# Gated delta-rule sandwich on 8 cores: another order of all engines, the second join level on 128 padded rows, x in two transfers

### What is the reference?

```python
# per layer: x = x + layernorm(attn(layernorm(x))); x = x + layernorm(ffn(layernorm(x)))
qkvz = (h @ W_qkvz).reshape(b, s, 16, 512)            # q, k, v, z of 16 heads of 128
q, k, v = silu(conv4(q)), silu(conv4(k)), silu(conv4(v))    # causal, 4 taps, per channel
beta, g = sigmoid(b_gate), -exp(A_log) * softplus(a + dt_bias)
gc = cumsum(g)
inv = inverse(I + strict_lower(k_beta @ k.T * decay))  # the reference uses chunks of 64
u, w = inv @ v_beta, inv @ (k_beta * exp(gc))
v_new = u - w @ S
out = (q * exp(gc)) @ S + (q @ k.T * decay) @ v_new;  S = S * exp(g_last) + k_dec.T @ v_new
y = (rmsnorm(out) * silu(z)) @ W_out
# ffn: ternary weights of scale mean(|W|); down(silu(up(x)) * gate(x))
```

### What does the change do?

x is loaded as two halves, one issued by SyncE and one by ScalarE, and each half's statistics are taken when it has landed. The level-1 products contract over all 128 rows: the lower half of X and of the new tile Y1 is filled with zeros by GpSimd, each product has one unit per 64 columns, and evictions, lifts and transposes are of one piece instead of two. All five engines have another order.

```diff
 "scalar":
-        xnT gates proj.K.0 proj.K.1 proj.K.2 at.0 at.1 gcb.0 at.2 proj.K.3 at.3 gcb.1 gcb.2 proj.K.4 gcb.3
-        silu_set silu.K.0 proj.K.5 proj.K.6 silu.K.1 ...
+        xnT gates proj.K.0 proj.K.1 proj.K.2 at.0 at.1 gcb.0 gcb.1 gcb.2 proj.K.3 at.2 proj.K.4 at.3 proj.K.5
+        gcb.3 silu_set silu.K.0 proj.K.6 silu.K.1 ...
 "tensor":
-        ... LM.0.0 LM.0.1 MY.0.0 MY.0.1 kq.0 vT.0.0 qT.2 vT.0.1 kq.1 LM.1.0
-        LM.1.1 LM.0.2 LM.0.3 MY.1.0 MY.1.1 MY.0.2 MY.0.3 kq.2 vT.1.0 LM.1.2 LM.1.3 vT.1.1 MY.1.2 vT.2.0 ye.0
-        vT.2.1 ye.1 MY.1.3 qT.3 kq.3 total st.0 ...
+        ... LM.0.0 LM.0.1 MY.0.0 MY.0.1 qT.2 vT.0.0 vT.0.1 kq.0 kq.1 LM.0.2
+        LM.0.3 LM.1.0 LM.1.1 MY.1.0 MY.0.2 MY.0.3 MY.1.1 kq.2 vT.1.0 LM.1.2 LM.1.3 vT.1.1 MY.1.2 MY.1.3 vT.2.0
+        ye.0 ye.1 kq.3 qT.3 vT.2.1 total st.0 ...
 "gpsimd":
-        clear fours rows.0 rows.1 rows.2 rows.3 preset masks.0 masks.1 masks.2 masks.3 consts proj.Q.0 ...
-        ... kroot.0 proj.Q.7 place.0 kp.0 lift.0 lift.1 kp.1 kp.2 kroot.1 place.1 kp.3
+        clear fours rows.0 rows.1 rows.2 rows.3 consts pad masks.0 masks.1 preset masks.2 masks.3 proj.Q.0 ...
+        ... proj.Q.7 kroot.0 kroot.1 lift.0 lift.1 kp.0 kp.1 kp.2 place.0 place.1 kp.3
 "sync":
-        small load.K.0 load.K.1 load.K.2 load.K.3 load.Q.0 wo.0 load.Q.1 load.Q.2 wo.1 load.Q.3 load.V.0 ...
+        load.K.0 load.K.1 small load.K.2 load.K.3 load.Q.0 load.Q.1 ... load.Z.3 wo.0 wo.1 ffn.0 ...
...
-            sp.dma_start(x_sb[:], x.rearrange("(a p) d -> p a d", p=P)).then_inc(x_loaded, 16)
+            sp.dma_start(x_sb[:, 0], x[0:P]).then_inc(x_loaded[0], 16)
+            act.dma_start(x_sb[:, 1], x[P:T]).then_inc(x_loaded[1], 16)
...
+                elif name == "pad":
+                    pool.memset(X[P // 2:], 0.0).then_inc(padded, 1)
+                    pool.memset(Y[1][P // 2:], 0.0).then_inc(padded, 1)
...
-                    for u in range(UG):
-                        side = half_of(u % 2)
-                        dst = ps[side, u // 2 * (P // 2):(u // 2 + 1) * (P // 2)]
-                        if name == "LM":
-                            ins = pe.matmul(dst, Lneg[high, g, u, low], M[high, g, u, high], start=True, stop=True)
-                        else:
-                            ins = pe.matmul(dst, X[side, g, u, :], Y1[side, g, u // 2, :], start=True, stop=True)
+                    each(step, lambda u: [(l_g[:, u, low], m_g[:, u, high])], P // 2, UG)      # LM, level 1
+                    each(step, lambda u: [(x_g[:, u, :], y_g[:, u, :])], P // 2, UG)           # MY, level 1
...
-                    ps = filled(step).rearrange("p a b -> p (a b)")[:, 0:HG * P // 2]
-                    act.activation(Y1[:, g].rearrange("p m c -> p (m c)"), ps, ACT.Copy).then_inc(y_made[1], 1)
+                    act.activation(Y[1][0:P // 2, g % 2], by_unit(step)[0:P // 2], ACT.Copy).then_inc(y_made[1], 1)
...
-                    act.activation(m_g[:, :, 0, P // 2:], ps[half_of(0)], ACT.Copy)
-                    act.activation(m_g[:, :, 1, P // 2:], ps[half_of(1)], ACT.Copy).then_inc(m_made[1], 1)
+                    act.activation(M[0:P // 2, g, :, P // 2:], by_unit(step)[0:P // 2], ACT.Copy).then_inc(m_made[1], 1)
...
-            layer_norm(lambda a: x_sb[:, a, :], lambda a: xn[:, a, :], 2, ln_step, 0, 1).then_inc(xn_ready, 1)
+            for a in range(2):
+                dve.wait_ge(x_loaded[a], 16)
+                dve.bn_stats(stats[:, a, :], x_sb[:, a, :]).then_inc(ln_step, 1)
...
-                    for side in range(2):
-                        to = P // 2 * side + BLK
...
-                        ins = dve.transpose(x_g, m_g)
+                    dve.transpose(X[BLK:2 * BLK, g, :, 0:BLK], M[0:BLK, g, :, BLK:2 * BLK]).then_inc(x_made[0], 1)
```

More of the change, by code:

```diff
@@ L37 @@
     "tensor": """
[L38 to L42, removed]
@@ L43 @@
-        LM.1.1 LM.0.2 LM.0.3 MY.1.0 MY.1.1 MY.0.2 MY.0.3 kq.2 vT.1.0 LM.1.2 LM.1.3 vT.1.1 MY.1.2 vT.2.0 ye.0
-        vT.2.1 ye.1 MY.1.3 qT.3 kq.3 total st.0 st.1 kS.0 ye.2 eg.3 kS.1 vT.3.0 vT.3.1 yo.0 yo.1 o.0 o.1 ye.3
-        st.2 st.3 kS.2 kS.3 oT.0 oT.1 yo.2 yo.3 o.2 o.3 out.0 oT.2 out.1 oT.3 out.2 out.3""",
-    "scalar": """
-        xnT gates proj.K.0 proj.K.1 proj.K.2 at.0 at.1 gcb.0 at.2 proj.K.3 at.3 gcb.1 gcb.2 proj.K.4 gcb.3
[L48 to L57, removed]
@@ new lines @@
+        ba proj.K.0 gc proj.K.1 proj.K.2 at.0 gcb.0 at.1 at.2 gcb.1 gcb.2 proj.K.3 at.3 proj.K.4 gcb.3 proj.K.5
+        proj.K.6 proj.K.7 proj.Q.0 kT.0 kU.0 gram.0.0 proj.Q.1 kU.1 gram.0.1 kT.1 gram.1.0 gram.1.1 kT.2
+        gram.2.0 kT.3 kU.2 kU.3 gram.2.1 proj.Q.2 proj.Q.3 gram.3.0 gram.3.1 proj.Q.4 proj.Q.5 proj.Q.6 eg.0
+        eg.1 eg.2 proj.Q.7 proj.V.0 proj.V.1 proj.V.2 proj.V.3 proj.V.4 proj.V.5 proj.V.6 proj.V.7 qT.0 qT.1
+        proj.Z.0 proj.Z.1 proj.Z.2 proj.Z.3 LM.0.0 LM.0.1 MY.0.0 MY.0.1 qT.2 vT.0.0 vT.0.1 kq.0 kq.1 LM.0.2
@@ new lines @@
+        LM.0.3 LM.1.0 LM.1.1 MY.1.0 MY.0.2 MY.0.3 MY.1.1 kq.2 vT.1.0 LM.1.2 LM.1.3 vT.1.1 MY.1.2 MY.1.3 vT.2.0
+        ye.0 ye.1 kq.3 qT.3 vT.2.1 total st.0 st.1 ye.2 kS.0 eg.3 kS.1 yo.0 vT.3.0 yo.1 vT.3.1 o.0 o.1 ye.3 st.2
+        st.3 kS.2 kS.3 oT.0 oT.1 yo.2 yo.3 o.2 o.3 out.0 oT.2 out.1 oT.3 out.2 out.3""",
+    "scalar": """
+        xnT gates proj.K.0 proj.K.1 proj.K.2 at.0 at.1 gcb.0 gcb.1 gcb.2 proj.K.3 at.2 proj.K.4 at.3 proj.K.5
+        gcb.3 silu_set silu.K.0 proj.K.6 silu.K.1 silu.K.2 silu.K.3 proj.K.7 silu.K.4 proj.Q.0 kT.0 kC.0 kU.0
+        proj.Q.1 kU.1 kT.1 silu.K.5 silu.K.6 kC.1 silu.K.7 kC.2 kT.2 kU.2 kT.3 kU.3 proj.Q.2 proj.Q.3 proj.Q.4
+        kC.3 proj.Q.5 xp pack.3.0 proj.Q.6 exp_set eg.0 kroot.0 proj.Q.7 proj.V.0 silu_set silu.Q.0 silu.Q.1
+        proj.V.1 proj.V.2 proj.V.3 silu.Q.2 silu.Q.3 exp_set kroot.1 tap.2.0 tap.2.1 proj.V.4 proj.V.5 eg.1
+        proj.V.6 eg.2 egl qT.0 silu_set tap.2.2 tap.2.3 tap.2.4 proj.V.7 z.0 z.1 tap.2.5 tap.2.6 tap.2.7 z.2 z.3
+        qT.1 place.3 LM.0.0 LM.0.1 silu.Q.4 silu.Q.5 silu.Q.6 silu.Q.7 place.2 MY.0.0 silu.V.0 silu.V.1 MY.0.1
+        qT.2 wsum.0 vT.0.0 vT.0.1 LM.0.2 LM.1.0 LM.0.3 LM.1.1 wsum.1 MY.1.0 MY.0.2 silu.V.2 silu.V.3 silu.V.4
+        MY.0.3 vT.1.0 LM.1.2 LM.1.3 MY.1.1 silu.V.5 wsum.2 vT.1.1 MY.1.2 MY.1.3 vT.2.0 vT.2.1 silu.V.6 st.0 qT.3
+        st.1 silu.V.7 exp_set eg.3 yo.0 vT.3.0 yo.1 vT.3.1 o.0 fac.0 o.1 fac.1 st.2 st.3 yo.2 yo.3 oT.0 oT.1 o.2
+        fac.2 o.3 fac.3 oT.2 oT.3""",
@@ L60 @@
         gram.0.0 gram.0.1 knorm.1 gram.1.0 gram.1.1 knorm.2 gram.2.0 gram.2.1 knorm.3 gram.3.0 gram.3.1 pack.3.1
[L61 to L64, removed]
+        pack.3.3 blocks sub.0.31 flip.1 flip.0 proj.V.0 proj.V.1 proj.V.2 kq.0 kq.1 YX.0.0 YX.0.1 proj.V.3
+        proj.V.4 proj.V.5 YX.0.2 YX.0.3 kq.2 proj.V.6 proj.V.7 ye.0 ye.1 kq.3 total below.0 ye.2 kS.0 kS.1
+        digits.0 fac.0 ye.3 fac.1 o.0 o.1 kS.2 kS.3 below.1 digits.1 fac.2 o.2 fac.3 o.3 below.2 digits.2""",
     "gpsimd": """
-        clear fours rows.0 rows.1 rows.2 rows.3 preset masks.0 masks.1 masks.2 masks.3 consts proj.Q.0
+        clear fours rows.0 rows.1 rows.2 rows.3 consts pad masks.0 masks.1 preset masks.2 masks.3 proj.Q.0
         proj.Q.1 pack.0.0 pack.0.1 pack.0.2 pack.0.3 pack.1.0 pack.1.1 pack.1.2 pack.1.3 pack.2.0 pack.2.1
-        pack.2.2 pack.2.3 pack.3.2 proj.Q.2 proj.Q.3 proj.Q.4 proj.Q.5 proj.Q.6 kroot.0 proj.Q.7 place.0 kp.0
-        lift.0 lift.1 kp.1 kp.2 kroot.1 place.1 kp.3""",
+        pack.2.2 pack.2.3 pack.3.2 proj.Q.2 proj.Q.3 proj.Q.4 proj.Q.5 proj.Q.6 proj.Q.7 kroot.0 kroot.1 lift.0
+        lift.1 kp.0 kp.1 kp.2 place.0 place.1 kp.3""",
     "sync": """
-        small load.K.0 load.K.1 load.K.2 load.K.3 load.Q.0 wo.0 load.Q.1 load.Q.2 wo.1 load.Q.3 load.V.0
-        load.V.1 load.V.2 load.V.3 load.Z.0 load.Z.1 load.Z.2 load.Z.3 ffn.0 ffn.1 ffn.2 wo.2 wo.3""",
+        load.K.0 load.K.1 small load.K.2 load.K.3 load.Q.0 load.Q.1 load.Q.2 load.Q.3 load.V.0 load.V.1 load.V.2
+        load.V.3 load.Z.0 load.Z.1 load.Z.2 load.Z.3 wo.0 wo.1 ffn.0 ffn.1 ffn.2 wo.2 wo.3""",
 }
@@ L208, in sandwich @@
         X = sb("X", [P, NG, UG, P // 2])
-        Y0, Y1 = sb("Y0", [P, 2, UG, P // 2]), sb("Y1", [P, NG, HG, P // 2])
+        Y = [sb("Y0", [P, 2, UG, P // 2]), sb("Y1", [P, 2, UG, P // 2])]
         lb = sb("lb", [P, BLK, BLK])
@@ L269, in sandwich @@
         xp = pair[:].rearrange("p (r c) -> p r c", r=BLK)
-        x_loaded, small_loaded = sem("x_loaded"), sem("small_loaded")
+        x_loaded, small_loaded = [sem(f"x_loaded{a}") for a in range(2)], sem("small_loaded")
         ffn_loaded = [sem(f"ffn_loaded{i}") for i in range(3)]
@@ L298, in sandwich @@
         inv_step, xp_ready = sem("inv_step"), sem("xp_ready")
-        gathered, turned_blocks, flipped, m_cleared = [sem(f"gathered_{name}") for name in ("pool", "dve", "act")], sem("turned_blocks"), sem("flipped"), sem("m_cleared")
```

(97 more changed lines are left out.)

### Where does the old version spend its time?

One profiled execution on the slowest core, in us unless ns is written; L12 is line 12 of the kernel. 1 busy time (PEld: TensorE's weight loads), 2 busy tenths in 40 slices (PEclk: granted clock), 3 DMA queues, 4 the chain that ended last, 5 costly groups with the idle time before them and its releaser, 6 DMA issues.

```text
span 149.0 us, 3325 instructions; the slowest of 8 cores (147.5 to 149.0 us)
## 1 busy us (share of the span) xinstructions
PE 134.9 (91%) x1084; PEld 118.8 (80%) x1084; DVE 121.4 (82%) x365; ACT 115.3 (77%) x347; POOL 75.1 (50%) x124
## 2 busy tenths in 40 slices
PE   7899999798999999999559999779999999999990
PEld 7878786597998888843159999579999999888980
DVE  0637998899699999999999579999469698497663
ACT  3134799999996569999999999999788955721981
POOL 7743999459988999999970490840011000000000
PEclk9999999999999999999985699968999999999999
DMA  3792762733103755451008980000044000000000
GB/s 113 166 310 84 225 204 24 265 138 67 74 4 141 165 177 170 129 156 56 0 0 284 235 328 7 0 4 0 2 133 154 1 0 4 0 0 0 4 0 35
DMA packets 3888, 14.38 MB, mean 97 GB/s; under 512 B 416, under 2 KB 928, under 8 KB 3488
## 3 DMA queue, kind: packets, MB, share of 16 engines
q1 hardware_dynamic: 3872, 14.17, 31.3%
HBM read 14.04 MB, written 0.13 MB: 95 GB/s over the span
## 4 chain that ended last, share of the span: by engine, by line
PE 47%; ACT 36%; DVE 9%; issue 4%; DMA 2%; DVEq 0%; ACTq 0%
PE work L636 9%; PE proj L602 8%; PE pair L636 8%; DVE chan_k L361 5%; PE proj L820 5%; ACT chan_v L907 4%; PE proj L636 4%; ACT L1046 3%; PE work L654 3%; ACT ffn_low L1111 2%; DMA x_sb<-in_x 2%; ACT chan_k L907 2%; ACT raw_v L919 2%; ACT L1048 2%; ACT Lneg L1002 2%
## 5 line engine op out<-in xcount | busy, mean ns | idle before, releaser
L602 PE MATMUL proj<-yo,w_raw 128*128 128x256 f32 (+1 forms) x192 | 37.8, 348 | 1.5 <-DVE chan_k L361 1.4
L602 PEld LDWEIGHTS proj<-yo,w_raw 128*128 128x128 f32 x192 | 31.4, 190 | 6.0 <-DVE chan_k L361 2.4
L361 DVE SCALAR_TENSOR_TENSOR chan_v<-raw_v,small,chan_v 128x255 f32<-128x255 f32 (+2 forms) x48 | 23.0, 551 | 0.1
L361 DVE SCALAR_TENSOR_TENSOR chan_k<-proj,small,chan_k 128x255 f32<-128x255 f32 (+2 forms) x48 | 19.0, 474 | 1.2 <-ACT chan_k L907 1.1
L479 POOL TENSOR_TENSOR chan_q<-chan_q,eg 128x512 f32<-128x512 f32 x4 | 7.5, 1876 | 23.5 <-PE pair L654 12.5
L456 POOL TENSOR_TENSOR chan_q<-chan_q,shifted 128x256 f32<-128x256 f32 x24 | 17.6, 733 | 1.9
L451 POOL TENSOR_TENSOR shifted<-raw_q,small 128x256 f32<-128x256 f32 x24 | 14.9, 622 | 0.0
L1172 DVE TENSOR_TENSOR pair<-prod,pair 128x110 f32<-128x110 f32 (+30 forms) x56 | 12.2, 260 | 0.2
L1167 DVE TENSOR_TENSOR prod<-lb,pair 128x110 f32<-128x110 f32 (+30 forms) x56 | 12.0, 251 | 0.3
L907 ACT ACTIVATE chan_k<-proj,small 128x256 f32<-128x256 f32 x16 | 6.6, 472 | 3.6 <-PE proj L602 3.6
L602 PE MATMUL proj<-w_raw,yo 128*128 128x512 f32 x16 | 7.6, 605 | 1.3 <-ACT zs L1057 1.1
(11 more groups left out here) (297 smaller groups left out, 381.7 us busy)
## 6 DMA issues: line engine op xcount, KB each, us to landing
w_raw<-in_w_pieces SPq DMA_DIRECT2D x16, 512.0 KB, 4.3
ffn_raw<-in_w_ffn SPq DMA_DIRECT2D x3, 1024.0 KB, 11.2
w_o<-in_w_out SPq DMA_DIRECT2D x4, 512.0 KB, 4.8
x_sb<-in_x SPq DMA_DIRECT2D x1, 256.0 KB, 3.5
small<-in_small SPq DMA_DIRECT2D x1, 144.5 KB, 3.2
out<-x_sb SPq DMA_DIRECT2D x1, 128.0 KB, 1.7
```

The lines of the kernel that those rows point to most:

```text
L361: engine.scalar_tensor_tensor(out=acc, in0=src, scalar=w_conv[:, s, h, TAPS - 1 - back:TAPS - back], in1=acc, op0=ALU.mult, op1=ALU.add).t ...
L602: ins = pe.matmul(ps, a, b, start=(i == 0), stop=(i == len(terms) - 1))
```

### How fast was the old version?

| what | value |
| --- | --- |
| median time, 3 runs | 150.72 us (150.44 to 150.99) |
| profiled execution: its own time | 150.7 us |
| its span, slowest core (all cores) | 149.0 us (147.5 to 149.0) |
| TensorE busy | 134.9 us, 91% |
| VectorE busy | 121.4 us, 82% |
| ScalarE busy | 115.3 us, 77% |
| GpSimd busy | 75.1 us, 50% |

### What was expected?

VectorE sets the end to about 83 us, ScalarE and TensorE are nearly full from 80 to 97, then TensorE is the chain. 150.7 - 0.3 - 0.7 + 0.1 + 0.8 = 150.6, less 0.4: 150.2 us, range 148.3 to 152.3.

### Did it help?

Change in run time: +2.4%.

The changed kernel takes 154.21 us (median of 4 runs, 153.97 to 154.51) against 150.66 us: ratio 1.0237, 95% interval 1.0216 to 1.0258. It is slower by 3.55 us and lies 1.9 us above the predicted range.

What follows compares the result with a forecast made beforehand.

Steps and rivals of the forecast that it cites:

- the start: VectorE's wait for x: two halves land sooner and first statistics overlap the second; 0.3 us gained, though `small` stands behind 1 MB.
- the slower end: Near 152.4 us if TensorE, from 80 to 90 us, hides none of eight join steps and `small` lands late; slower 0.37.
- K taps: VectorE's idle 0.73 us at 27.21, waiting for ScalarE's first tap, should go by the new scalar order: 0.7 us gained.
- Joins: Eight second-level steps cost TensorE about 0.4 us more each; six hide in idle time, two behind 97 us lose 0.8 us.
- The evictions: ScalarE in the joins: LM grows from 0.38 to about 0.58 us, MY shrinks from two copies to one; about 0.1 us.
- The rest of the reordering: Lifts ahead of kp.0, LM.0.2 and LM.0.3 ahead of LM.1.0, two w_o pieces out of the early stream: 0.4 us gained.
- Direction: Sign for the whole kernel: 150.2 us against 150.7; faster 0.45, within 0.3% 0.18, slower 0.37.

### Why was the prediction wrong?

**The main cause.** The load of `small` (144.5 KB: the tap weights, W_ba, the gate constants) was moved behind two weight pieces of 512 KB. On the slowest core it landed 7.9 us after its issue instead of 3.2 us, at about 10 us, and the first product that reads it (W_ba, the head of the gate chain) waited 1.4 to 3.2 us on the eight cores. With this load alone put back the changed kernel was at 1.0024 of the kernel before instead of 1.0237, and with this load alone moved in the kernel before, that kernel was at 1.0328. Nothing else of the change comes near: the changed code under the old orders was at 0.998. With the late load the rest of the change gave back 0.9% (1.0328 less 1.0237): on the slowest core the part behind VectorE's substitution (the inversion of the diagonal blocks) took 73.2 us, where it took 74.9 to 75.3 us on the slowest three with the load alone moved.

**The step that failed: the start.** The prediction saw that `small` would stand behind 1 MB and booked the start as 0.3 us gained all the same. It priced the earlier x and gave the later `small` no term; a late landing stood only among the conditions of the slower end. A lower bound was in the trace of the kernel before: between 5 and 10 us its slowest core moved 292 GB/s, and by that rate the 1 MB ahead of `small` takes 3.6 us. The slack was just that (`small` landed at 4.5 us, the first product that reads it ran at 8.14 us), and an earlier x takes from it, so a wait was likely. The landing in fact moved by 5.6 us, 0.9 us by the later issue and 4.7 us by the longer way from issue to landing. On the slowest core the first tap of the convolution on VectorE came 4.63 us later, not 0.3 us earlier.

**What was not seen: the clock.** While TensorE waits for `small` it is idle; after that, five of the eight cores had a mean granted clock of 0.50 to 0.69 between 10 and 15 us (0.50 is the whole stretch at the 1.2 GHz level), where all cores had 1.00 before. On the slowest, the stretch from the W_ba product to the first tap grew from 6.1 to 8.76 us. Nine more products of ones by ones, issued only to keep TensorE busy, cut the wait to 1.28 us or less, kept the clock at 1.00 on all cores and took the time from 154.2 us (ratio 1.0237) to 153.0 us (1.016). So about 1.2 us of the loss is the clock, and about 2.0 us the late landing itself. This is the pattern of the Trainium skill, "TensorE: Matmul & The Clock Gate", section "HAM oscillation — how this bites in real kernels": a wait for a DMA ahead of a burst of products brings the array back to the lower clock, and the burst starts cold. The trace agrees in part. On two cores the first projection ran wholly at the lower level and took 3.76 us instead of 1.97 us, and on three more it took 2.81 to 3.66 us; but one core waited 3.08 us and kept its full clock, and another waited 1.37 us and lost it. What decides between the cores is open.

**The order of loads.** The sixteen engines that carry a queue's transfers were full (DMA share 0.98 from 5 to 10 us on the slowest core), and `small` waited for what was issued ahead of it. The Trainium skill, "DMA: Bandwidth & Descriptors", section "Queues, rings and completion order", says that each engine consumes the descriptors of a ring in order. The trace agrees: 7.9 us behind 1 MB, and 2.9 to 3.5 us in the four kernels that had it in front. It was not the bytes ahead alone: by 10 us the slowest core had moved 1.9 MB (190 GB/s), where x, the two pieces and `small` are 1.46 MB, so part of the pieces issued behind `small` had moved too.

**K taps: right, larger, and given back.** Of the convolution of the K channels on VectorE, 0.7 us was forecast to go by the new order of ScalarE. It was 1.3 us (all 48 taps in 18.8 us instead of 20.1 us); beside the wait of 0.73 us that was counted, one of 0.40 us went too. The new orders made VectorE wait 3.8 us at the steps that follow, where the triangular matrices are scaled and packed, instead of about 1.2 us, so that the work for the substitution began 34.06 us after the first tap instead of 32.93 us: 1.1 us lost in net. It is the orders that do this: the changed code under the old orders took 59.2 to 59.3 us from the first tap to the end of the substitution on all eight cores, as before, and with the new orders 60.3 to 60.5 us. The prediction followed the gain to the end of the taps only, and not to the next step that VectorE waits for.

**Joins: price right, place wrong.** A join step whose products run over all 128 rows costs TensorE 0.98 us instead of 0.52 us, close to the forecast of 0.4 us more. Of the eight such steps two were booked on the end, as 0.8 us. No cost at the end was measured: with padded joins and x in two transfers under the old orders the ratio was 0.998 (0.9957 to 1.0007), with x in two transfers alone 0.9993 (0.9971 to 1.0015). Even with the two intervals taken at their far ends the joins cost less than the 0.8 us (1.0007 over 0.9971, about 0.5 us). The added 3.7 us filled idle time of 1.75 us between 94 and 98 us, and TensorE kept its full clock from 95 to 105 us where the kernel before had 0.79 and 0.87 on the same core. With padded joins the clock stayed at 1.00 from 90 to 105 us on all eight cores, and with x in two transfers alone it did so on none. That it is the filled gaps that kept the clock is an inference; no run filled them by other work. The evictions, ScalarE's copies of the results, came out as forecast: 0.59 us instead of 0.38 us for the first product of a join, and one of 0.59 us instead of two of 0.38 us for the second.

**x in two transfers.** 0.3 us was forecast for the start; alone it was worth nothing measurable (0.9993, interval 0.9971 to 1.0015, wide enough to hold 0.3 us).

**The rest of the reordering.** It was booked as 0.4 us gained. Against the old orders under the same code (0.998), the new orders with `small` in front were at 1.0024: 0.4% apart, with intervals that overlap. Behind the substitution they win (73.2 to 74.8 us to the end instead of 74.3 to 75.5 us), ahead of it they lose the 1.1 us above. With the load in front, the cores with 73.2 to 73.3 us kept a clock of 0.98 to 1.00 from 80 to 85 us, and those with 74.7 to 74.8 us had 0.55 to 0.56 there; the slowest core sets the time, and the fall may be why the gain does not reach the time. Why these three cores were at the lower level for longer was not tested.

**Direction.** The forecast of 0.5 us gained was made of small terms; one unpriced term of 2.1% (3.2 us) on the first chain outweighed all of them.

### What carries over to other kernels?

Before a load is moved back in a queue, add up the bytes that then stand ahead of it, divide by the rate that the trace shows for that stretch, and compare with the first instruction that reads it. Take the result as a lower bound: here it said 3.6 us and the landing moved by 5.6 us. A small tensor that opens the chain goes first. Count the cold clock as well as the wait, and give TensorE something to do where a wait can't be taken away. Price an added product by what the engine does in that stretch: where it waits for an eviction anyway, padding may cost the end nothing.

### What did the hardware show?

- With one program and one launch, the wait for the same load ran from 1.37 to 3.17 us over the eight cores, and the first tap, which also hangs on the clock behind the wait, from 15.25 to 18.84 us. The time of a launch is the worst of eight, so jitter of a first load counts in full: the best core of the changed kernel had a span of 148.7 us, less than the slowest core before.
- A core that kept its full clock at the start did not keep all of its lead: core 2 of the changed kernel had its first tap 2.21 us earlier than core 0 and a span only 0.3 us shorter, since it took 75.1 us instead of 73.2 us behind the substitution. The lower clock's 2.66 us at the start of the slowest core were worth about 1.2 us of the kernel's time, as the run with nine more idle products shows.
- With the load in front, cores that ended the substitution within 0.05 us of each other (73.98 to 74.03 us) ended up to 1.6 us apart (147.2 to 148.8 us), with a granted clock from 80 to 85 us of 0.98 to 1.00 or of 0.55 to 0.56.
- Twice as much array work per join step (128 rows by 64 columns against 64 by 64) took 0.98 us instead of 0.52 us for 16 fp32 matmul instructions, and the granted clock from 90 to 105 us was 1.00 on all eight cores, where the same orders with the smaller products had a stretch of 0.59 to 0.91 on each core when x alone was split.
